# The experts' stage: down product last in each block, weight loads issued by ScalarE, deeper buffers in the combine

## The edit

It puts the down product last in TensorE's iteration, and the engines that feed it follow: ScalarE takes the silu before the down product, VectorE copies the turned gated rows before it gates. The experts' weights are loaded from ScalarE's queue, groups 0 and 1 ahead of the loop and group i + 2 at block 4i. In the combine the planes get four buffers for two, and all of x and s is loaded from SyncE during the loop, behind the row loads of groups 8 to 15. The room for that comes from freeing `xt_hi`, `xt_lo`, `meta` and `slot_i` ahead of the stage.

```diff
-        FG = 2
+        FG, RP = 2, 4
...
-        pl = sb("pl", [P, 2, TOPK, FG * DM])
-        xo, so = sb("xo", [P, 2, FG * DM]), sb("so", [P, 2, FG * DM])
+        pl = sb("pl", [P, RP, TOPK, FG * DM])
+        xo, so = sb("xo", [P, FGROUPS, FG * DM]), sb("so", [P, FGROUPS, FG * DM])
...
         def _(sp):
...
             for g in range(GROUPS):
                 rows(g)
-                if g < EXPERTS // EG:
-                    weights(g)
-
-            for q in range(2):
-                sp.dma_start(xo[:, q, :].rearrange("p (t d) -> p t d", d=DM), tok(x_dram)[q]).then_inc(xs_in[q], 16)
-                sp.dma_start(so[:, q, :].rearrange("p (t d) -> p t d", d=DM), tok(s_dram)[q]).then_inc(xs_in[q], 16)
+                q = g - EXPERTS // EG
+                if 0 <= q < FGROUPS:
+                    for dst, src in ((xo, x_dram), (so, s_dram)):
+                        sp.dma_start(dst[:, q, :].rearrange("p (t d) -> p t d", d=DM), tok(src)[q]).then_inc(xs_in[q], 16)
...
             for q in range(FGROUPS):
-                wait(sp, silu_done, q - 1)
+                wait(sp, silu_done, q - RP + 1)
...
         def _(pe):
...
-                for stage, lag in ((turn_rows, 0), (down, L_D), (hidden, L_H), (turn_hidden, L_U)):
+                for stage, lag in ((turn_rows, 0), (hidden, L_H), (turn_hidden, L_U), (down, L_D)):
...
         def _(act):
+            def weights(i):
+                cols = slice(i * EG * FW, (i + 1) * EG * FW)
+                for z, src in enumerate((wg_dram, wu_dram)):
+                    act.dma_start(w[:, :, z, cols], src.rearrange("(k p) n -> p k n", p=P)[:, :, cols]).then_inc(w_in[i], 16)
+                act.dma_start(wd[:, i * EG:(i + 1) * EG, :], wd_dram.rearrange("(e f) d -> f e d", f=FW)[:, i * EG:(i + 1) * EG, :])\
+                  .then_inc(w_in[i], 16)
...
+            weights(0)
+            weights(1)
             for n in range(BLOCKS + L_D):
-                for stage, lag in ((take_rows, 0), (take_down, L_D), (silu, L_H)):
+                if n % EG == 0 and n // EG + 2 < EXPERTS // EG:
+                    weights(n // EG + 2)
+                for stage, lag in ((take_rows, 0), (silu, L_H), (take_down, L_D)):
...
-                if q + 2 < FGROUPS:
-                    act.dma_start(xo[:, q % 2, :].rearrange("p (t d) -> p t d", d=DM), tok(x_dram)[q + 2]).then_inc(xs_in[q % 2], 16)
-                    act.dma_start(so[:, q % 2, :].rearrange("p (t d) -> p t d", d=DM), tok(s_dram)[q + 2]).then_inc(xs_in[q % 2], 16)
...
         def _(dve):
...
-                for stage, lag in ((gated, L_H), (take_hidden, L_U)):
+                for stage, lag in ((take_hidden, L_U), (gated, L_H)):
...
+        feat.close()
         experts_phase(nc, f1_gate, f1_up, f1_down, expert_d, sorted_d, ident, planes, x1, s1, out)
```

More of the change, by code:

```diff
@@ L1916, in experts_phase @@
         w_in, rows_in = [sem(f"w_in{i}") for i in range(EXPERTS // EG)], [sem(f"rows_in{i}") for i in range(RX)]
-        sent, planes_in = [sem(f"sent{i}") for i in range(RY)], [sem(f"planes_in{i}") for i in range(2)]
-        xs_in, out_sent = [sem(f"xs_in{i}") for i in range(2)], [sem(f"out_sent{i}") for i in range(2)]
+        sent, planes_in = [sem(f"sent{i}") for i in range(RY)], [sem(f"planes_in{i}") for i in range(RP)]
+        xs_in, out_sent = [sem(f"xs_in{i}") for i in range(FGROUPS)], [sem(f"out_sent{i}") for i in range(2)]
         block = ctx.enter_context(nc.Block())
@@ L1925, in _ @@
             sp.dma_start(etab[:, :, :], expert_d.rearrange("z p a -> a z p")).then_inc(tab_in, 16)
[L1927 to L1932, removed]
             def rows(g):
@@ L1951, in _ @@
             for q in range(FGROUPS):
-                wait(sp, silu_done, q - 1)
+                wait(sp, silu_done, q - RP + 1)
                 for k in range(TOPK):
-                    sp.dma_start(pl[:, q % 2, k, :].rearrange("p (t d) -> p t d", d=DM),
-                                 tok(y_d[k * T:(k + 1) * T, :])[q]).then_inc(planes_in[q % 2], 16)
+                    sp.dma_start(pl[:, q % RP, k, :].rearrange("p (t d) -> p t d", d=DM),
+                                 tok(y_d[k * T:(k + 1) * T, :])[q]).then_inc(planes_in[q % RP], 16)
             for q in range(2):
@@ L2035, in _ @@
                 wait(act, out_sent[q % 2], 16 * (q // 2))
-                act.activation(res[:, q % 2, :], pl[:, q % 2, 0, :], ACT.Silu).then_inc(silu_done, 1)
+                act.activation(res[:, q % 2, :], pl[:, q % RP, 0, :], ACT.Silu).then_inc(silu_done, 1)
                 act.wait_ge(added, q + 1)
                 act.dma_start(tok(out)[q], res[:, q % 2, :].rearrange("p (t d) -> p t d", d=DM)).then_inc(out_sent[q % 2], 16)
-                if q + 2 < FGROUPS:
-                    act.dma_start(xo[:, q % 2, :].rearrange("p (t d) -> p t d", d=DM), tok(x_dram)[q + 2]).then_inc(xs_in[q % 2], 16)
-                    act.dma_start(so[:, q % 2, :].rearrange("p (t d) -> p t d", d=DM), tok(s_dram)[q + 2]).then_inc(xs_in[q % 2], 16)
         @block.vector
@@ L2081, in _ @@
             for q in range(FGROUPS):
-                dve.wait_ge(planes_in[q % 2], 64 * (q // 2 + 1))
-                dve.tensor_tensor(pl[:, q % 2, 0, :], pl[:, q % 2, 0, :], pl[:, q % 2, 1, :], ALU.add).then_inc(near_done, 1)
+                dve.wait_ge(planes_in[q % RP], 64 * (q // RP + 1))
+                dve.tensor_tensor(pl[:, q % RP, 0, :], pl[:, q % RP, 0, :], pl[:, q % RP, 1, :], ALU.add).then_inc(near_done, 1)
                 dve.wait_ge(near_done, q + 1)
                 dve.wait_ge(far_done, q + 1)
-                dve.tensor_tensor(pl[:, q % 2, 0, :], pl[:, q % 2, 0, :], pl[:, q % 2, 2, :], ALU.add).then_inc(both_done, 1)
+                dve.tensor_tensor(pl[:, q % RP, 0, :], pl[:, q % RP, 0, :], pl[:, q % RP, 2, :], ALU.add).then_inc(both_done, 1)
                 dve.wait_ge(silu_done, q + 1)
-                dve.wait_ge(xs_in[q % 2], 32 * (q // 2 + 1))
-                dve.tensor_tensor(res[:, q % 2, :], res[:, q % 2, :], so[:, q % 2, :], ALU.mult).then_inc(gated_done, 1)
+                dve.wait_ge(xs_in[q], 32)
+                dve.tensor_tensor(res[:, q % 2, :], res[:, q % 2, :], so[:, q, :], ALU.mult).then_inc(gated_done, 1)
                 dve.wait_ge(gated_done, q + 1)
-                dve.tensor_tensor(res[:, q % 2, :], res[:, q % 2, :], xo[:, q % 2, :], ALU.add).then_inc(added, 1)
+                dve.tensor_tensor(res[:, q % 2, :], res[:, q % 2, :], xo[:, q, :], ALU.add).then_inc(added, 1)
         @block.gpsimd
@@ L2104, in _ @@
             for q in range(FGROUPS):
-                pool.wait_ge(planes_in[q % 2], 64 * (q // 2 + 1))
-                pool.tensor_tensor(pl[:, q % 2, 2, :], pl[:, q % 2, 2, :], pl[:, q % 2, 3, :], ALU.add).then_inc(far_done, 1)
+                pool.wait_ge(planes_in[q % RP], 64 * (q // RP + 1))
+                pool.tensor_tensor(pl[:, q % RP, 2, :], pl[:, q % RP, 2, :], pl[:, q % RP, 3, :], ALU.add).then_inc(far_done, 1)
 def recurrent_layers(nc, x, w_xg, w_bcdt, conv_bc, dt_prm, prm, w_out, f0_gate, f0_up, f0_down,
@@ L2120, in recurrent_layers @@
         ident, causal = sb(ctx, "ident", [P, P]), sb(ctx, "causal", [P, P])
-        xt_hi, xt_lo = sb(ctx, "xt_hi", [P, KT, T], F32R), sb(ctx, "xt_lo", [P, KT, T], F32R)
+        feat = ctx.enter_context(ExitStack())
+        xt_hi, xt_lo = sb(feat, "xt_hi", [P, KT, T], F32R), sb(feat, "xt_lo", [P, KT, T], F32R)
         constants_phase(nc, ident, causal)
@@ L2136, in recurrent_layers @@
             layernorm_phase(nc, "ln1", None, ident, xt_hi, xt_lo, x=x1_sb, xn_dram=xn1)
-        meta, slot_i = sb(ctx, "meta", [P, NT, 3 * TOPK]), sb(ctx, "slot_i", [P, NT, TOPK], mybir.dt.int32)
+        meta, slot_i = sb(feat, "meta", [P, NT, 3 * TOPK]), sb(feat, "slot_i", [P, NT, TOPK], mybir.dt.int32)
         router_phase(nc, xt_hi, xt_lo, w_router, ident, meta, slot_i, expert_d)
         attention_phase(nc, xt_hi, xt_lo, w_qkv, b_qk, b_v, w_o, b_o, ident, s1, meta, slot_i, xn1, sorted_d)
+        feat.close()
         experts_phase(nc, f1_gate, f1_up, f1_down, expert_d, sorted_d, ident, planes, x1, s1, out)
```

## What the kernel has to compute

```python
# x: layer input, s: attention output, xn: normalized rows (2048 x 256)
router_weights = top4_softmax(xn @ gate)                  # 2048 x 32, four non-zero
gate_up = jnp.einsum('TD,EDF->TEF', xn, gate_up_proj)     # 32 experts, F = 2 * 96
g, u = jnp.split(gate_up, 2, axis=-1)
gated = u * silu(g)
next_states = jnp.einsum('TEF,EFD->TED', gated, down_proj)
ffn = (next_states * router_weights[..., None]).sum(axis=1)
out = x + silu(ffn) * s
```

## Where the time went without the edit

| what | value |
|---|---|
| time, median of 3 runs | 2018.82 us (2016.5 to 2021.18) |
| the profiled execution: time, span | 2017.87 us, 2016.1 us |
| busy over the span: PE, DVE, ACT, POOL | 84%, 68%, 70%, 46% |
| experts' stage: first load issued, first hidden product, last down product ended | 1721.0, 1730.3, 1959.9 us |
| 1665 to 1690 us (attention): PE busy, granted clock | 23.6 of 25 us, 1.00 |
| 1730 to 1750 us (first blocks): PE busy, granted clock, DMA | 15.4 of 20 us, 0.87, 307 GB/s |
| 1790 to 1810 us (blocks in the middle): PE busy, granted clock, DMA | 14.5 of 20 us, 1.00, 99 GB/s |
| 1990 to 2016 us (combine): PE, DVE busy, DMA | 0, 13.0 of 26 us, 242 GB/s |

### Profiler output for the unedited kernel

The page is one execution under the profiler, slowest core; times in us unless marked ns, Lnnn a source line. Parts: engine busy times, 40 slices in busy tenths (PEclk is TensorE's granted clock), DMA queues, the critical chain, the costliest instruction groups (busy, mean ns, idle before and its releaser), DMA issues. The chain is left out here.

```text
span 2016.1 us, 41125 instructions
## 1 busy us (share of the span) xinstructions
PE 1685.1 (84%) x11559; PEld 1393.7 (69%) x11559; DVE 1373.5 (68%) x3085; ACT 1419.5 (70%) x2650; POOL 934.5 (46%) x933
## 2 busy tenths in 40 slices
PE   4997379999999999999999999534999998577760
PEld 3886258888888888888888888523666665455540
DVE  5333768988899888998889988555866856222224
ACT  4333369999999999999999999321867867344430
POOL 0001027767777677776777767501224224244432
PEclk9998689999999999999999999756999999899995
DMA  3004821111111111111111111311333333853318
GB/s 105 11 21 117 234 55 44 48 43 33 42 43 47 43 33 42 43 47 43 33 42 43 47 33 30 114 59 46 74 81 91 85 74 80 239 154 101 101 59 265
DMA packets 155547, 148.33 MB, mean 74 GB/s; under 512 B 53175, under 2 KB 137918, under 8 KB 155330
## 3 DMA queue, kind: packets, MB, share of 16 engines
q1 hardware_dynamic: 127330, 107.63, 20.0%
q10 hardware_dynamic: 19728, 20.38, 3.4%
q0 software_dynamic: 8400, 19.29, 2.8%
HBM read 90.79 MB, written 47.91 MB: 69 GB/s over the span
## 5 line engine op out<-in xcount | busy, mean ns | idle before, releaser
L985 DVE SCALAR_TENSOR_TENSOR ssm_y<-ssm_px,ssm_prm,ssm_y 128x511 f32<-128x511 f32 (+2 forms) x384 | 286.6, 746 | 14.9 <-ACT ssm_y L906 5.9
L1091 POOL TENSOR_TENSOR ssm_h_lo<-ssm_t,ssm_h_hi 128x512 fp32r<-128x512 f32 x128 | 165.7, 1294 | 96.2 <-ACT ssm_h_hi L952 96.2
L1079 POOL TENSOR_TENSOR ssm_t<-ssm_t 128x384 f32<-128x384 f32 x128 | 129.7, 1014 | 131.0 <-DVE ssm_t L1039 130.9
L1003 DVE SCALAR_TENSOR_TENSOR ssm_m_t<-ssm_pd,cb_m 128x512 f32<-128x512 f32 x256 | 175.2, 684 | 12.2 <-ACT ssm_pd L926 11.4
L1575 ACT ACTIVATE at_pe_<-at_sc,at_nm 128x128 f32<-128x128 f32 (+3 forms) x256 | 136.3, 546 | 49.0 <-DVE at_nm L1657 45.5
L926 ACT ACT_TABLE_LOAD x128 | 164.2, 1283 | 2.3
L1097 POOL TENSOR_TENSOR sq_acc<-sq_acc,ssm_sq 128x512 f32<-128x512 f32 x128 | 165.6, 1294 | 0.1
L913 ACT ACT_TABLE_LOAD x127 | 162.9, 1283 | 2.2
L1085 POOL TENSOR_TENSOR ssm_t<-ssm_t,ssm_sg 128x512 f32<-128x512 f32 x128 | 164.1, 1282 | 0.1
L2102 POOL DMA_INDIRECT planes<-moe_y,moe_oid x95 | 92.9, 978 | 147.7 <-ACT moe_y L2027 147.4
L926 ACT ACTIVATE ssm_pd<-ssm_pd 128x512 f32<-128x512 f32 x256 | 149.0, 582 | 7.9 <-PE ssm_pd L828 2.4
(11 more groups left out here) (336 smaller groups left out, 5227.4 us busy)
## 6 DMA issues: line engine op xcount, KB each, us to landing
ssm_er<-ecum SPq DMA_DIRECT2D x256, 96.0 KB, 2.7
sorted<-blank ACTq DMA_DIRECT2D x1, 12730.0 KB
moe_xr<-sorted SPq DMA_DIRECT2D x23, 536.0 KB, 4.0
at_stack<-at_split SPq DMA_DIRECT2D x192, 64.0 KB, 2.3
ssm_w_raw<-in_w_xg SPq DMA_DIRECT2D x16, 512.0 KB, 3.6
moe_pl<-planes SPq DMA_DIRECT2D x32, 256.0 KB, 4.8
ssm_wo_raw<-in_w_out SPq DMA_DIRECT2D x16, 257.0 KB, 3.1
moe_w<-in_f_gate SPq DMA_DIRECT2D x8, 384.0 KB, 5.6
```

The lines of the kernel that those rows point to most:

```text
L985: dve.scalar_tensor_tensor(y[:, j % 2, i:SEQ], px[:, 0:SEQ - i], prm[:, j, 3 - i:4 - i], y[:, j % 2, i:SEQ], ALU.mult, ALU.add).then_inc(t ...
L1003: dve.scalar_tensor_tensor(m_t[:, j % R, e, :], pd[:, :], 1.0, cb_m[:, c:c + CPB, :].rearrange("p c i -> p (c i)"), ALU.min, ALU.mult)\
L1091: pool.tensor_tensor(h_lo[:, j % 2, :], h[:, j % R, :], h_hi[:, j % 2, :].bitcast(F32), ALU.subtract)\
```

## Expected

The prediction took TensorE's own 1.67 us a block to bound the experts' loop once its wait went. Its terms, 55 - 6 + 9 = 58 us less, took 2018.8 to about 1960 us, 8 in 10 between 1945 and 1977.

## Measured

The kernel now needs 4.7% less time.

The changed kernel takes 1923.46 us (median of 4 runs, 1922.83 to 1924.18), where the kernel before takes 2018.9 us in the same comparison: a ratio of 0.9528, 95% interval 0.9511 to 0.9544, or 95 us less. The profiled execution has a span of 1922.5 us.

The account below looks back on a forecast made before the run.

Parts of the forecast that it names:

- A block costs TensorE's own 1.67 us: Experts' steady loop: a block falls from 2.25 us to 1.67 as TensorE's 0.58 us wait goes, 95 x 0.58 = 55 us less.
- The register loads, 0.56 us every fourth block, stay: Experts' loop on TensorE: the register loads keep costing 0.56 us every fourth block, so no gain was counted.
- ScalarE's issues, 6 us: First groups of the experts' stage: weight-load issues now stand ahead of ScalarE's activations, charged as 6 us more.
- The combine, 9 us for four buffers and early loads of x and s: Combine, eight groups in 40.9 us: with four plane buffers and earlier residual loads VectorE's 4 us chain remains, 9 us less.
- With VectorE taking the copy first, the ring of waits (hidden product, silu, gating, copy, down product) is open: Experts' loop: down product last and VectorE's copy first mean the ring no longer closes inside one iteration; the 55 us gain.
- TensorE losing its clock in the denser loop: Experts' loop: cold clock, a block about 3.2 us, time near 2085 us; given little, with slower in all at 0.03.

## Afterwards

### Why the prediction was right in direction and too small

The main cause of the measured 95 us is the order of work within an iteration, on all three engines. With only these orders put back the kernel took 2007.7 us, 84 us more than the 1923.5 us of the changed kernel. The prediction named this mechanism: in the kernel before, the down product's operand was made only behind the gating that waits for the same iteration's hidden product, so TensorE stood still for 0.58 us in each of 95 blocks. What failed is the size: two terms of its sum, the cost of a block (24 us) and the register loads (13 us).

**A block costs TensorE's own 1.67 us: wrong, it costs 1.41 to 1.42 us.** The 1.67 us were taken from the start of the down product to the end of the last transpose (1802.11 to 1803.78 in the trace before). That span counts two things that a TensorE without idle time does not pay. The first product behind a wait is slower to hand over: the down product's start and the next start lie 0.53 us apart in the trace before, 0.43 us in the trace after. And the last product is counted to its end, 0.38 us, where the next start follows after 0.22 us. Together these are 0.10 + 0.16 = 0.26 us, the whole difference. The trace before had most of this; its timeline of TensorE shows the hidden product's 0.81 us followed by the next start after 0.66 us:

```profile
1802.64 0.81 PE L1990 MATMUL moe_ph<-moe_w,moe_xt 128*128 x4
1803.30 0.27 PE L1997 MATMUL moe_pt<-ident,moe_h 128*96 128x128 f32 x1
```

In the trace after, the starts within a block follow each other by 0.22, 0.65, 0.11 and 0.43 us, and TensorE is busy for 20.00 of 20 us. The term was 95 x 0.58 = 55 us; it measured 95 x 0.83 = 79 us (2.25 us a block before, 1.42 after), 24 us more.

The Trainium skill, page "TensorE: Matmul & The Clock Gate", section "Step-by-step: what each phase is for", says that the drain of one matmul overlaps the fill of the next, and that a product by itself therefore costs more than one in a stream. The trace agrees on both: the hidden product takes 0.81 us from first start to last end and 0.65 us from its start to the next, and the down product's 0.53 us behind a wait become 0.43 us in the stream.

**The register loads, 0.56 us every fourth block, stay: wrong, they are nearly gone.** TensorE's sequencer loads the weights' offsets for four blocks into registers ahead of every fourth hidden product. From one such hidden product to the next, four blocks took 9.56 us before, four times 2.25 and 0.56 more; after, four blocks take 5.67 us, four times 1.42. TensorE's timelines, before and then after:

```profile
1798.05 0.91 PE L1990 MATMUL moe_ph<-moe_w,moe_xt 128*128 x4 [0.30 <-issue]
...
1807.61 0.91 PE L1990 MATMUL moe_ph<-moe_w,moe_xt 128*128 x4 [0.30 <-issue]
```

```profile
1799.47 0.81 PE L1982 MATMUL moe_ph<-moe_w,moe_xt 128*128 x4
...
1805.14 0.83 PE L1982 MATMUL moe_ph<-moe_w,moe_xt 128*128 x4
```

Over 24 places this is about 13 us. With VectorE's order alone changed a place still cost 0.57 us. With TensorE's order alone changed, four blocks took 7.85 us, four times 1.96: a place held the hidden product up by 0.2 to 0.5 us, and the waits that this kernel has anyway took most of that in. In TensorE's old order one product, the down product, stands between its wait and the load; in the new order the down product and the row transposes stand there, and in the dense loop of the changed kernel there is no wait at all. With the register loads made for two blocks at a time, the kernel before lost 0.99 us at each place and the changed one 0.4 to 0.6 us. So the places cost time on TensorE's sequencer, and the new order hides about half a microsecond of each. That the sequencer does the loads while products queued ahead still run is the likely reason; it was argued from this and not shown.

**ScalarE's issues, 6 us: too high, but of the right kind.** ScalarE's three weight loads held up a copy that TensorE needed in five places, 3.2 us in sum, and the first hidden product came 10.2 us behind the stage's first issue by SyncE, for 9.3 before: some 4 us. With the weight loads put back on SyncE the time was 1928.1 us, not distinguishable, with TensorE waiting 5.9 us for weights. From 1745 to 1785 us, where the weights still arrive, the transfers ran at 320 GB/s with the loads on ScalarE's queue and at 314 with them on SyncE's.

**The combine, 9 us for four buffers and early loads of x and s: right.** It takes 34.9 us for 40.9, and the last output leaves 2.0 us sooner, 8 us in all. VectorE's chain bounds it, 4.4 us a group where 4 were estimated. With the orders put back it took the same 34.9 us.

**With VectorE taking the copy first, the ring of waits (hidden product, silu, gating, copy, down product) is open: incomplete.** ScalarE's order was not named. With TensorE's order alone the kernel took 1971.4 us: ScalarE, still scaling the down product before the silu, closed a ring of its own. With VectorE's order alone it took 1979.5 us. The ScalarE order was not tried by itself, nor any two of the three without the third.

**TensorE losing its clock in the denser loop, the rival for slower: did not happen.** The granted clock is 1.00 from 1790 to 1810 us, with TensorE busy for 20.00 of 20 us, and 1.00 near the end of the loop.

The sum of the loop by what was measured: 79 us for the blocks, 13 us for the register loads, less 3 us of waits behind ScalarE's issues, 89 us against the 88 us of the timelines.

### What to carry to other kernels

In a software pipeline across engines, try the stage with the youngest operand last in every engine's iteration, and change all engines that take part: with two of the three left in the old order TensorE kept waiting, and the kernel took 1971 and 1980 us for 1923. To forecast what an engine needs once it no longer waits, add up the distances from start to start of its instructions, not the time from a first start to a last end. Costs that stand right behind a wait (here register loads) can vanish with it, as 13 us did here, so they are no fixed part of the new period.

### What the runs showed of the hardware

- A place of TensorE register loads cost 0.56 us for the offsets of four blocks and 0.99 us for those of two, in the kernel before. That the shorter load costs more was not expected and is not explained. In the changed kernel the loads of four cost nothing that shows (four blocks 5.67 us, four times 1.42), those of two 0.4 to 0.6 us.
- The issue of one weight load took 0.41 to 0.49 us for the first three on ScalarE's queue, up to 2.13 us for the ninth, 6.7 us later, and up to 2.98 us on SyncE's queue in the run with the loads there. ScalarE's next activation started only behind its issues (the last one done at 1757.99 us, the activation at 1758.10).
